# Contiguous projection weights, and first-pass magnitude pieces moved behind the prologue, in an eight-core transformer layer

## What was changed

The host lays out wq_comp, wq_up and wk with wv so that each partition's part lies in one piece, and wk and wv come in one load. The first pass takes 16 pieces, none in the prologue: step j of the query loop sums piece j, and the request for piece j + 2 stands behind that for row block j + 11. Attention takes 36 pieces, in 72 halves, nine in every sixteen pairs of heads (before: one in every second pair). The masks' requests move by a few positions.

```diff
-G1, G2, G3 = 20, 32, 36
+G1, G2, G3 = 16, 36, 36
@@ sync_program
+    def weight_in(n):
+        if n >= 2:
+            e.wait_ge(K.s_gp1, n - 1)
+        e.dma_start(out=K.f32(O_GP1 + n % 2 * 4096, 2048),
+                    in_=K.gamma_chunk(n)).then_inc(K.d_gam[n % 2], 16)
+
-    for u in range(NSRC):
-        if u + 2 < NSRC:
-            hidden_in(u + 2)
-        if u >= 2:
-            e.wait_ge(K.s_gp1, u - 1)
-        e.dma_start(out=K.f32(O_GP1 + u % 2 * 4096, 2048),
-                    in_=K.gamma_chunk(u)).then_inc(K.d_gam[u % 2], 16)
+    for u in range(2, 11):
+        hidden_in(u)
+    weight_in(0)
+    weight_in(1)
+    for j in range(NT):
+        if j + 11 < NSRC:
+            hidden_in(j + 11)
+        if j + 2 < G1:
+            weight_in(j + 2)
@@ masks
-        if n in (5, 9, 13):
-            mask_in((n - 1) // 4 + 1)
+        if n in (5, 10, 14):
+            mask_in(n // 5 + 1 if n < 14 else 4)
@@ gpsimd_program
-    e.dma_start(out=K.bf(O_WK, 2048).rearrange("p (c q) -> p c q", q=128),
-                in_=K.wk_in.rearrange("(c p) o -> p c o", p=128)
-                ).then_inc(K.d_wk, 16)
...
+    e.dma_start(out=K.bf(O_WK, 4096), in_=K.wkv_in).then_inc(K.d_wkv, 16)
+    e.dma_start(out=K.bf(O_WQC, 8192), in_=K.wqc_in).then_inc(K.d_wqc, 16)
...
+    e.dma_start(out=K.bf(O_WQU, 8192), in_=K.wqu_in).then_inc(K.d_wqu, 16)
@@ scalar_program, attention
-        if m % 2 == 0 and m // 2 < 2 * G2:
-            n = m // 2
+        if m < NPAIR and m * 9 // 16 != (m + 1) * 9 // 16:
+            n = m * 9 // 16
@@ vector_program
     for u in range(6):
         x_moments(u + 1)
         x_scale(u)
-        magnitude(u)
...
     for u in range(6, 10):
         x_moments(u + 1)
         x_scale(u)
-        magnitude(u)
...
             x_scale(j + 10)
             if j + 11 < NSRC:
                 x_moments(j + 11)
-            magnitude(j + 10)
+        magnitude(j)
@@ kernel (host)
+    wqc = asf(wqc.reshape(NKC, 128, QC).transpose(1, 0, 2)).reshape(128, -1)
+    wqu = asf(wqu.reshape(4, 128, D).transpose(1, 0, 2)).reshape(128, -1)
+    wkv = np.concatenate([w.reshape(NKC, 128, HD).transpose(1, 0, 2)
+                          .reshape(128, -1) for w in (wk, wv)], axis=1)
```

More of the change, by code:

```diff
@@ L123, in __init__ @@
         self.h_in = din("h", [RT + HALO, D])
[L124 to L127, removed]
+        self.wqc_in = din("wq_comp", [128, NKC * QC])
+        self.wqu_in = din("wq_up", [128, 4 * D])
+        self.wkv_in = din("wkv", [128, 2 * NKC * HD])
         self.qnw_ap = din("q_norm_w", [HD, 1])
@@ L182, in __init__ @@
                                               sem("d_tab"))
-        self.d_wk, self.d_wv = sem("d_wk"), sem("d_wv")
+        self.d_wkv = sem("d_wkv")
         self.d_wqc, self.d_wqu = sem("d_wqc"), sem("d_wqu")
@@ L393, in gpsimd_program @@
                 ).then_inc(K.d_sink, 16)
-    e.dma_start(out=K.bf(O_WQU, 8192).rearrange("p (c q) -> p c q", q=2048),
-                in_=K.wqu_in.rearrange("(c p) o -> p c o", p=128)
-                ).then_inc(K.d_wqu, 16)
+    e.dma_start(out=K.bf(O_WQU, 8192), in_=K.wqu_in).then_inc(K.d_wqu, 16)
     def left(g):
@@ L470, in block @@
                 e.wait_ge(K.s_kvev, n - 1)
-            if n < 2:
-                e.wait_ge(K.d_wv if i else K.d_wk, 16)
+            if n == 0:
+                e.wait_ge(K.d_wkv, 16)
             if n == 4:
@@ L1437 @@
         in_maps.append({
-            "h": hs, "wq_comp": wqc, "wq_up": wqu, "wk": wk, "wv": wv,
+            "h": hs, "wq_comp": wqc, "wq_up": wqu, "wkv": wkv,
             "q_norm_w": qnw.reshape(HD, 1), "k_norm_w": knw.reshape(HD, 1),
```

## The computation

```python
def quantize(w):
    gamma = mean(abs(w))
    return clip(round(w / (gamma + 1e-8)), -1, 1)

n = layernorm(x)                                   # x: (2, 8192, 2048)
q = rms(rope(heads(n @ wq_comp @ wq_up)))          # 2048 -> 512 -> 16 heads of 128
k = rms(rope(n @ wk)); v = n @ wv                  # one head of 128
p = softmax([mask(q k^T / sqrt(128)), sink])       # window of 512
a = (p v) in 4 groups @ out_w1 -> 8192 @ out_w2
x = x + a
n = layernorm(x)
out = x + (sigmoid(n @ quantize(w1).T) * (n @ quantize(w2).T)) @ quantize(w3).T
```

## Where the time went without the edit

| what | value |
|---|---|
| measured time | 3217.2 us |
| profiled execution, time / span of the slowest core | 3212.15 us / 3210.2 us |
| PE, DVE, ACT busy in the span | 86%, 43%, 28% |
| chain that ended last: PE / DMA / DVE / ACT | 68% / 13% / 6% / 5% |
| of it, loads of feed-forward weights | 12% |
| VectorE idle before the magnitude line L1039 | 197.4 us |
| the magnitude line L1039, of one | 2283 ns x20 |
| magnitudes in attention, ScalarE idle before L883 (620 to 1280 us) | 33.0 us |

### Profiler output for the unedited kernel

The page is one execution under the profiler, slowest core; times in us unless marked ns, Lnnn a source line. Parts: engine busy times, 40 slices in busy tenths (PEclk is TensorE's granted clock), DMA queues, the critical chain, the costliest instruction groups (busy, mean ns, idle before and its releaser), DMA issues.

```text
span 3210.2 us, 42676 instructions; the slowest of 8 cores (3185.7 to 3210.2 us)
## 1 busy us (share of the span) xinstructions
PE 2751.1 (86%) x15684; PEld 1469.9 (46%) x15960; DVE 1377.5 (43%) x2438; ACT 903.1 (28%) x1430; POOL 24.7 (1%) x45
## 2 busy tenths in 40 slices
PE   0244366788899999899999999999999999988999
PEld 0223233677778544444444444444444444433444
DVE  2334544788899533433333334444444341051000
ACT  1223443677788565322212221000000000000000
POOL 0000000000000000000000000000000000000000
PEclk9776678899999999999999999999999999998999
DMA  8322212666766498654445553344433274484332
GB/s 179 116 94 79 79 53 51 147 135 153 159 143 148 171 326 316 231 175 164 165 166 177 177 177 107 127 136 138 136 126 126 88 267 138 133 260 138 135 128 84
DMA packets 112923, 485.60 MB, mean 151 GB/s; under 512 B 14144, under 2 KB 39376, under 8 KB 78928
## 3 DMA queue, kind: packets, MB, share of 16 engines
q1 hardware_dynamic: 65328, 332.88, 30.8%
q10 hardware_dynamic: 35456, 102.77, 9.1%
q0 software_dynamic: 11936, 47.20, 8.5%
HBM read 473.38 MB, written 56.62 MB: 165 GB/s over the span
## 4 chain that ended last, share of the span: by engine, by line
PE 68%; DMA 13%; issue 6%; DVE 6%; ACT 5%; SPq 0%; ACTq 0%; DVEq 0%
PE PS L661 38%; PE PS L673 17%; DMA arena<-ffn_w 12%; PE PS L560 4%; PE PS L485 2%; PE PS L573 2%; PE PS L585 2%; PE PS L622 1%; PE PS L503 1%; ACT arena L715 1%; DVE bst L1006 1%; ACT arena L906 1%; DMA x_mid<-arena 1%; DVE arena L1182 1%; ACT arena L918 1%
## 5 line engine op out<-in xcount | busy, mean ns | idle before, releaser
L661 PE MATMUL PS<-arena 128*128 128x512 bf16 x5519 | 1211.2, 379 | 10.9 <-DVE arena L1278 5.0
L661 PEld LDWEIGHTS PS<-arena 128*128 128x128 bf16 x5632 | 551.4, 98 | 670.0 <-issue 6.9
L673 PE MATMUL PS<-arena 128*128 128x512 bf16 x2760 | 611.3, 381 | 32.0 <-DVE arena L1338 18.4
L673 PEld LDWEIGHTS PS<-arena 128*128 128x128 bf16 x2816 | 276.4, 98 | 366.8 <-issue 38.0
L1315 DVE TENSOR_TENSOR arena<-arena,PS 128x1024 bf16<-128x1024 f32 x88 | 107.5, 1222 | 713.8 <-PE PS L661 713.8
L940 ACT ACTIVATE arena<-PS 128x1024 f32<-128x1024 f32 x88 | 90.0, 1023 | 1028.5 <-PE PS L661 1028.5
L1278 DVE SCALAR_TENSOR_TENSOR arena<-arena,thr 128x2048 bf16<-128x2048 f32 (+1 forms) x154 | 315.2, 2047 | 16.8 <-DVE arena L1274 0.9
L560 PE MATMUL PS<-arena 128*128 128x256 bf16 x2048 | 251.2, 277 | 0.2 <-issue 0.2
L1182 DVE CUSTOM_DVE_ANT_0 arena<-PS,arena,sinkb 128x640 f32<-128x640 f32 x256 | 238.9, 938 | 0.3 <-issue 0.3
L439 PE MATMUL PS<-idn,arena 128*128 128x128 bf16 x320 | 38.1, 300 | 221.3 <-ACT arena L751 103.5
L847 ACT ACTIVATE arena<-arena,negm 128x641 bf16<-128x641 f32 x256 | 211.3, 829 | 54.9 <-DVE negm L1182 54.3
(11 more groups left out here) (96 smaller groups left out, 1800.0 us busy)
## 6 DMA issues: line engine op xcount, KB each, us to landing
arena<-ffn_w SPq DMA_DIRECT2D x210, 1024.0 KB, 6.9
arena<-ffn_w SPq DMA_DIRECT2D x108, 512.0 KB, 5.3
arena<-hid_mid ACTq DMA_DIRECT2D x32, 1408.0 KB, 8.2
arena<-h SPq DMA_DIRECT2D x36, 1024.0 KB, 6.0
arena<-out_w POOLq DMA_DIRECT2D x32, 1024.0 KB, 10.3
hid_mid<-arena ACTq DMA_DIRECT2D x88, 256.0 KB, 5.3
x_mid<-arena ACTq DMA_DIRECT2D x16, 1024.0 KB, 6.7
arena<-x_mid SPq DMA_DIRECT2D x32, 512.0 KB, 5.7
```

The source lines that it names most:

```text
L661: m = e.matmul(K.PS[:, pc:pc + 512], K.bf(wq + kc * 128, 128), K.bf(F_LN2T + kc * RT + hf * 1024 + nn * 512, 512), start=(kc == 0), stop=( ...
L673: return e.matmul(K.PS[:, i * 512:(i + 1) * 512], K.bf(F_LN2T + c // 11 * F_PIECE + c % 11 * 512 + i // 2 * 128, 128), K.bf(w3_slot(g // 4 ...
```

## A guess before measuring

The prediction took the first pass to be bound by magnitude loads in lock step with its row blocks. From 3217 us it took 156 for the first pass and added 30 for attention: about 3090 us, range 3045 to 3135.

## On the chip

Run time went down by 0.62%.

The changed kernel takes 3199 us where the kernel before takes 3217 us: a ratio of 0.9938, 95% interval 0.9913 to 0.9963. That is about 19 us, 0.6%, where 127 us had been forecast. Some executions of both kernels ran with one die at a lower clock and are left out of the ratio. The profiled execution took 3203.51 us, the span of its slowest core is 3202.0 us.

A forecast was written before the change was run, and what follows sets the result against it.

The forecast's parts named there:

- the lock step of magnitude loads in the prologue: First pass: each prologue step pays a whole 1 MB load in line, 8.02 us, and takes about 16 us.
- the query loop gains 48 us: Query loop of the first pass: twelve steps gain 54 us, less 6 us for pieces in the last four.
- two row buffers make a step of 7 us: Prologue: row request and landing about 7 us, arithmetic another 6 us; two steps share the buffers, so 7 us each.
- the first query starts near 110 us: End of the prologue: first queries near 110 us, at 217.76 us before, so 108 us gained.
- the faster weights: Kernel start: the contiguous layout should land the first compressed weight sooner than 43.9 us; it then waits for nobody.
- attention's stalls are damped to 30 us: Attention: sixteen times two halves fall in neighbouring pairs, ScalarE stalls about 3.5 us each time; 30 us charged.
- The way to end not faster: Stalls undamped in attention (66 us), prologue at 10 us or more, loop unchanged: about 3208 us; within 2% 0.06, slower 0.02.

## Looking back

### Why the prediction was wrong

The change moved 110 us out of the first pass, and its nine halves of a magnitude piece (a load of weights whose absolute values ScalarE sums) in every sixteen pairs of heads put 88 us back into attention; about 19 us were left of a forecast 127. The main cause is shown from both sides. With the old spacing of one half in every second pair put back into the changed kernel, attention fell from 591 to 512 us and the whole ran at 0.9696 of the time before. With the new spacing alone put into the kernel before, attention rose from 503 to 591 us and the whole ran at 1.0263.

- **That the lock step of magnitude loads in the prologue bound the first pass: right.** In the new trace no such load ends a wait before 450 us, and the first pass ends 110 us sooner.
- **That the query loop gains 48 us: about right.** It went from 347 to 289 us, 58 us.
- **That two row buffers make a step of 7 us and the first query starts near 110 us: wrong, it started at 163.7.** Two things were missed. First, VectorE's program has the moments of block u + 1 ahead of the scale of block u. The scale of u + 1 thus waits for the rows of u + 2, which are requested only when u is normalised. The two buffers work as one, and the step is 10.5 us, transfer and arithmetic in series. With the two turned round and nothing else, the step fell to 5 to 6 us and the first query came 36 us sooner. Second, the faster weights were taken as a gain only. They crowded out the rows: the second row block's moments began at 45.05 us instead of 17.22. With the old layout put back they began at 16.07 us, and the first query came 14 us sooner.
- **That attention's stalls are damped to 30 us: wrong, this is the term that lost the most.** The size of a stall was about right: 3.5 us was forecast, and the sixteen waits in neighbouring pairs sum to 62.5 us on core 0, 3.9 us each; that is about the rise of the waits, from 45.5 to 106.0 us. The error was to charge about half of sixteen such stalls. The only ground given was that ScalarE idles under 1 us in two pairs, and that does not halve a stall of 3.5 us; and idle time of the engine that stalls is not slack of the engine that bounds. ScalarE idled because it waited for VectorE, and all three engines of the stage were nearly full. A late eviction by ScalarE stops TensorE's transposes, whose wait for it rose from 37.8 to 105.7 us, and TensorE had no time to catch up: with 71 of the 72 loads left out and all 72 magnitudes kept, TensorE was busy for 422.6 of 425 us, and attention took 464.5 us.
- **Not counted at all: the clock after a stall.** TensorE's granted clock falls after these standstills: after one of 5.51 us it was 0.57 of full speed from 503 to 507 us, a mix of the two levels of 1.2 and 2.4 GHz, and ten transposes took 1.23 us instead of 0.72. Over the whole of attention the granted clock was 0.92 instead of 0.96 (core 1), and TensorE needed about 20 us more for the same products. The Trainium skill, "TensorE: Matmul & The Clock Gate", section "Part 1: The HAM clock gate", names the same two levels for an idle and a busy engine. The trace agrees: after a standstill of 6.90 us the granted clock was 0.50 from 475 to 479 us, and once TensorE had been busy again it was 1.00.

So the 88 us are made of 67 us by which TensorE stood still for longer (117 instead of 50 us, median of the cores) and 20 us by which it took longer for the same products (475 instead of 455 us). ScalarE's eight more magnitudes (1.23 us each) add nothing that shows: with all 72 of them and without the waits, attention was shorter than before the change. That the wait and not the work is what counts is shown by this run without loads; it also takes traffic away (83 instead of 130 GB/s), and a share of that in its gain beyond the kernel before stays open.

Of the 109 us by which the time missed the forecast, 58 are attention's (88 instead of 30) and 46 the first pass's (110 instead of 156). The way to end not faster that the prediction named itself, stalls passed on undamped and steps of 10 us or more, gave 3208 us and came nearest, with 0.08 for all that is not faster by over 2%. In part that is luck: it put the gain at 75 us, where 110 were measured, and the stalls at 66, where attention lost 88, and it took the step for bound by transfers, which it was not.

### What to carry to other kernels

A load into a single buffer has a shortest period: the use, the request and the landing. When work is moved into a stage, compare this period with the shortest gap between two uses, not with the mean rate. Here a use with a free pair ahead of it mostly found its half there, and each of the sixteen in a neighbouring pair waited. Halving the pieces in the same space did not help where both halves emptied together: with quarters in two buffers attention took 604 us, not 591. In a stage where three engines are nearly full, charge such a wait in whole, and the clock that it costs on top. A ring of two buffers overlaps only if the program order of the engine that frees a buffer doesn't put the next buffer's first use ahead of it.

### What the runs showed of the hardware

A faster layout of one transfer made others slower. Two runs that differ in the layout of the projection weights (and in wk and wv as one load or two) show it. These are the two DMA queues of core 0 in the first 60 us (packets, MB, share of 16 engines); q0 carries the projection weights, q1 what SyncE asks for, here rows and one table. The changed kernel with the old layout:

```profile
q0 software_dynamic: 6752, 5.25, 66.2%
q1 hardware_dynamic: 1296, 5.93, 30.4%
arena<-h SPq DMA_DIRECT2D x5, 1024.0 KB, 10.5
```

The changed kernel as it is:

```profile
q0 software_dynamic: 464, 5.25, 54.8%
q1 hardware_dynamic: 1008, 3.84, 19.8%
arena<-h SPq DMA_DIRECT2D x3, 1024.0 KB, 26.7
```

The same bytes of weights came in 464 packets instead of 6752, so each packet was about fifteen times as large. The rows' queue moved 3.84 instead of 5.93 MB, and a load of rows took 26.7 us to land instead of 10.5 (median). The Trainium skill, "DMA: Bandwidth & Descriptors", section "Queues, rings and completion order", says that an engine takes turns between its queues packet by packet. The trace is in line with that, as larger packets in one queue left the other a smaller share, but no run here varied the packet size alone.
